# Dividing eight PSUM banks between scores and v/o tiles: four and two in place of three and three

## What was changed

Scores use four banks (0, 1, 2, 7) in turn in place of three, and TensorE waits for the maxima of four slots back instead of three. The jobs use two banks (5, 6) in place of three, and a job waits for the reading of the job two back instead of three back. The number and the order of the instructions on each engine stay.

```diff
+        def score_bank(n):
+            return bank[(0, 1, 2, 7)[n % 4]]
+
         def job_bank(b, job):
-            return bank[5 + (JOB_BASE[b] + JOBS[b].index(job)) % 3]
+            return bank[5 + (JOB_BASE[b] + JOBS[b].index(job)) % 2]
...
-                            ins = dve.tensor_tensor_reduce(out=exps(n)[:, c0:c1], in0=bank[n % 3][:, c0:c1],
+                            ins = dve.tensor_tensor_reduce(out=exps(n)[:, c0:c1], in0=score_bank(n)[:, c0:c1],
...
             def bank_free(b, job):
 
                 k = JOBS[b].index(job)
-                if k < 3:
+                if k < 2:
                     return
-                kind, c, i = JOBS[b][k - 3]
+                kind, c, i = JOBS[b][k - 2]
...
-                        wait(pe, s_raw, n - 2)
-                        triple(bank[n % 3], qt[:, 0, h, i * P:(i + 1) * P], qt[:, 1, h, i * P:(i + 1) * P],
+                        wait(pe, s_raw, n - 3)
+                        triple(score_bank(n), qt[:, 0, h, i * P:(i + 1) * P], qt[:, 1, h, i * P:(i + 1) * P],
```

## The program it belongs to

```python
x = x + xattn(layernorm(x), ctx_2048, ...)
    # xattn, B=4, S=512, DIM=512, H=16, D=128, N_IMG=257:
    q     = rms_norm(x @ q_w + q_b, nq_s).reshape(B, S, H, D)
    k_txt = rms_norm(txt_ctx @ k_w + k_b, nkt_s);   v_txt = txt_ctx @ v_w + v_b
    k_img = rms_norm(img_ctx @ ki_w + ki_b, nki_s); v_img = img_ctx @ vi_w + vi_b
    out   = sdpa(q, k_txt, v_txt) + sdpa(q, k_img, v_img)
    return out.reshape(B, S, INNER) @ o_w + o_b
x = x + ffn(layernorm(x), w1, w2, w3)
    # ffn: bitlinear(silu(bitlinear(x, w1)) * bitlinear(x, w3), w2), hidden 1408
```

## The kernel as it stood

| what | us or share |
|---|---|
| median of 3 runs | 1282.86 (1282.04 to 1283.64) |
| profiled execution's own time | 1284.85 |
| its span | 1283.1 |
| TensorE (PE) busy | 1179.1, 92% |
| VectorE (DVE) busy | 1079.9, 84% |
| ScalarE (ACT) busy | 898.9, 70% |
| GpSimd (POOL) busy | 452.2, 35% |
| mean granted TensorE clock | 0.975 of full speed |

### One profiled run, no edit

One profiled execution on the slowest core, in us unless ns is written; L12 is line 12 of the kernel. 1 busy time (PEld: TensorE's weight loads), 2 busy tenths in 40 slices (PEclk: granted clock), 3 DMA queues, 4 the chain that ended last, 5 costly groups with the idle time before them and its releaser, 6 DMA issues.

```text
span 1283.1 us, 21041 instructions
## 1 busy us (share of the span) xinstructions
PE 1179.1 (92%) x6156; PEld 604.7 (47%) x6167; DVE 1079.9 (84%) x3019; ACT 898.9 (70%) x2024; POOL 452.2 (35%) x959
## 2 busy tenths in 40 slices
PE   4976279999999999999999999998999999999998
PEld 2455234444345844443448544443477444434443
DVE  6898578999759789999579699996697999967885
ACT  6999847877338767876387588771775888745774
POOL 0332104555214335554034255550231455542230
PEclk8988689999999999999999999999999999999999
DMA  9859577998595959998867599977767799794443
GB/s 351 307 196 374 217 292 152 189 216 163 107 287 165 287 174 235 186 202 156 219 220 249 198 201 190 213 155 171 248 180 256 201 194 195 159 262 140 111 109 97
DMA packets 404819, 263.80 MB, mean 206 GB/s; under 512 B 348225, under 2 KB 365249, under 8 KB 393442
## 3 DMA queue, kind: packets, MB, share of 16 engines
q1 hardware_dynamic: 404440, 262.39, 77.5%
q10 hardware_dynamic: 266, 0.08, 0.0%
HBM read 138.91 MB, written 36.86 MB: 137 GB/s over the span
## 4 chain that ended last, share of the span: by engine, by line
PE 39%; DVE 13%; issue 11%; ACT 5%; POOL 3%; DMA 1%; SPq 1%; DVEq 0%; ACTq 0%
PE psum L1791 10%; PE psum L1793 10%; PE psum L1792 10%; PE psum L2011 5%; DVE ring L1638 5%; ACT ring L1114 4%; PE psum L2021 3%; POOL snmax L881 2%; DVE ring L1622 2%; DMA pt<-ring 1%; DVE xres L1590 1%; DVE acc_q L1432 1%; DVE smax L1622 1%; SPq L764 1%; DVE ring L1279 0%
## 5 line engine op out<-in xcount | busy, mean ns | idle before, releaser
L1114 ACT ACTIVATE ring<-ring,snmax 128x257 f32<-128x257 f32 (+1 forms) x512 | 254.6, 499 | 122.0 <-POOL snmax L881 122.0
L1791 PE MATMUL psum<-xc,ws 128*128 128x255 f16 (+2 forms) x768 | 240.9, 314 | 30.6 <-ACT ring L1007 11.9
L1792 PE MATMUL psum<-xc,ws 128*128 128x255 f16 (+2 forms) x768 | 240.7, 313 | 0.0
L1793 PE MATMUL psum<-xc,ws 128*128 128x255 f16 (+2 forms) x768 | 240.6, 313 | 0.0
L1622 DVE CUSTOM_DVE_ANT_0 ring<-psum,rob,rq 128x257 f32<-128x257 f32 (+1 forms) x512 | 225.3, 479 | 2.6 <-PE psum L1793 2.6
L1638 DVE SCALAR_TENSOR_TENSOR ring<-ring,srp 128x257 f16<-128x257 f32 (+1 forms) x512 | 223.3, 481 | 0.3 <-ACT ring L1123 0.3
L881 POOL TENSOR_SCALAR snmax<-smax 128x2 f32<-128x2 f32 x256 | 85.3, 333 | 277.8 <-DVE smax L1622 277.8
L891 POOL TENSOR_SCALAR ring<-ring,srec 128x255 f16<-128x255 f32 x256 | 141.0, 551 | 25.3 <-DMA pt<-ring 1.2
L1123 ACT ACTIVATE ring<-ring,srp 128x257 f16<-128x257 f32 x256 | 127.7, 499 | 1.5 <-POOL srp L887 1.4
L1791 PEld LDWEIGHTS psum<-xc,ws 128*128 128x128 f16 x768 | 76.6, 100 | 72.5 <-issue 32.6
L1791 PE MATMUL psum<-pt,vt 128*128 128x512 f16 x256 | 97.6, 381 | 13.4 <-DMA pt<-ring 12.7
(11 more groups left out here) (256 smaller groups left out, 2437.6 us busy)
## 6 DMA issues: line engine op xcount, KB each, us to landing
ws<-w_split SPq DMA_DIRECT2D x50, 1024.0 KB, 6.8
ws<-w_split SPq DMA_DIRECT2D x60, 512.0 KB, 5.3
w_split<-ws SPq DMA_DIRECT2D x16, 1024.0 KB, 5.3
w_split<-pt SPq DMA_DIRECT2D x8, 1024.0 KB, 7.6
vt<-in_L_ffn_w_dram SPq DMA_DIRECT2D x8, 704.0 KB, 9.6
ffn_t<-vt SPq DMA_DIRECT2D x3, 1408.0 KB, 10.5
qt<-in_L_xattn_q_w_dram SPq DMA_DIRECT2D x8, 512.0 KB, 9.7
vt<-in_ctx_dram SPq DMA_DIRECT2D x4, 1024.0 KB, 6.0
```

The lines of the kernel that those rows point to most:

```text
L1114: e = act.activation(exps(n)[:, c0:c1], exps(n)[:, c0:c1], ACT.Exp, bias=snmax[:, n % 8, k:k + 1], accum_out=ssum[:, n % 8, k:k + 1])
L1791: pe.matmul(dst, lh, rh, start=first, stop=False)
L1792: pe.matmul(dst, lh, rl, start=False, stop=False)
L1793: return pe.matmul(dst, ll, rh, start=False, stop=last)
```

## On the chip

The kernel now needs 0.73% more time.

| | before | after |
|---|---|---|
| median, 6 runs each, us | 1283.01 (1281.71 to 1285.68) | 1293.11 (1290.33 to 1295.75) |
| ratio, with 95% interval | 1 | 1.0073 [1.0053, 1.0093] |
| span of the profiled execution, us | 1283.1 | 1291.8 |
| mean granted TensorE clock | 0.975 | 0.973 |

The head of the page after: busy time, share of the span and instructions of each engine. The work is that of before, and the busy times differ from it by 0.4% or less; what was added is waits.

The account below looks back on a forecast made before the run. VectorE was taken to bound the middle of each core stage. Job-pool waits of 2.3 + 1.0 + 1.0 + 2.9 + 0.6 + 0.4 summed to 8.2 us, taken as 7.3: 1290.2 us, range 1284.5 to 1294.5.

Parts of the forecast that it names:

- In the middle of a core VectorE is the limit, not the score banks: Middle of each core stage: VectorE busy 19.81 and 19.83 of 20 us; a fourth score bank gives it nothing to do earlier.
- The extra lead of TensorE is lost at the end of the stage: End of each stage: o tiles wait for late VectorE reads, losing the lead; opposite outcome about 1282 us, faster chance 0.07.
- The start of the first batch: First batch: v0,1 waits for the last-keys bank until 177.04, with the k norms behind it; about 2.3 us lost.
- v1,1 waiting for the second last-keys copy: First batch: v1,1, begun at 192.67, would wait for ScalarE's copy beginning at 193.58 and taking 0.68; about 1.0 us counted.
- o2,0 and o3,0 in the first batch: Near the first batch's end: both tiles wait for VectorE to read their banks; 1.0 us for o2,0, 2.9 for o3,0.
- The later batches: Second and third batches: o3,1 waits for a bank read, 0.3 us each; the last batch may lose 0.4 us.
- The 7.3 us taken in place of the sum of 8.2: Whole kernel: total loss lowered from 8.2 to 7.3 us, since some may fall into waits that exist already.

## Afterwards

### Why the prediction was right in direction and range, and where its sum was short

The kernel went from 1283.0 to 1293.1 us (ratio 1.0073 [1.0053, 1.0093]); 1290.2 was forecast. The main cause is the pool of two banks for the v and o tiles in the first batch. With that pool alone, and the scores on three banks as before, the kernel took 1292.7 us (1.0076). With the first batch left as it was, and the others on four score banks and two job banks, it took 1283.7 us (1.0003). In the traces the first batch ends 10.4 us later with the change, and that is the whole loss.

- **In the middle of a core VectorE is the limit, not the score banks.** Right as far as was tested. In 20 us windows VectorE was busy 19.8 us before and after. The waits of the weight loads for a score bank in the second core fell from 8.4 to 0.9 us, and nothing of it was gained there: that core took 166.7 us before, and 167.6 us both with the change and with the two job banks alone, its scores on three banks. A fourth score bank together with three job banks throughout was not tried, as there are eight banks in all.
- **The extra lead of TensorE is lost at the end of the stage.** Right for the second core: TensorE was 2.1 us ahead at the last score and then waited 2.08 us for the bank of o2,1. The bank is only one of two things that take it: with three job banks again in that part the wait moved on to the last head's values, which follow a transpose (4.18 us in place of 2.27). In the last core some 1.4 us may be left of it then, by two traces (165.3 and 165.2 us against 166.7); that was not isolated.
- **The start of the first batch, forecast 2.3 us.** Right in its mechanism, too small: 4.6 us. v0,1 had to wait for the last-keys bank, and the k norms came behind it. What was missed is the granted clock: after the 6.0 us of idle time it was 0.54 (177 to 182 us), near the lower level of 1.2 GHz, and the 12 matmuls of v0,1 took 4.8 us in place of 2.6. With 24 filler matmuls in the idle time the granted clock stayed at 1.00, v0,1 took 2.6 us, and the kernel 1289.2 us (1.0051 [1.0036, 1.0067], which overlaps the interval of the change, so the 2.2 us are shown by the traces and not by the time). The Trainium skill, in "TensorE: Matmul & The Clock Gate", section "Part 1: The HAM clock gate", says that activity releases the throttle and that the throttled state is the default; the trace agrees, since filler activity alone took the slow stretch away.
- **v1,1 waiting for the second last-keys copy, forecast 1.0 us.** It cost 1.7. In the kernel before, that copy ends 1.6 us behind the start of v1,1 (193.58 + 0.68 against 192.67); the prediction counted 1.0 of it and gave no reason. The copy came 4.7 us later than before (198.29 against 193.58), as the rest of the start did, so the whole 1.6 us remained. This term was not tested by a run of its own.
- **o2,0 and o3,0 in the first batch, forecast 1.0 and 2.9 us.** They measured 1.1 and 3.0. With three banks from the output jobs of group 2 on, in all batches, the kernel took 1287.7 us (1.0043 [1.0021, 1.0065]), 5.4 us less than with the change; in the trace the first batch got 3.9 us shorter.
- **The later batches, forecast 0.3, 0.3 and 0.4 us.** Too small to be told by time. In the traces the shift stays between 10.35 and 10.49 us from the second to the fourth batch's first projection. Within that the second core is 0.9 us longer than before and the head behind it 0.8 us shorter, and the third core is 1.95 us shorter and the head behind it 2.05 us longer. The last step, to the feed-forward part, gave 1.35 us back where 0.4 us of loss was forecast. The third and the fourth core of the kernel before each had a stretch of slow matmuls (at 875.6 and 1148.0 us) that the changed kernel's trace has not. The change was not shown to be behind that.
- **The 7.3 us taken in place of the sum of 8.2** allowed for waits that would swallow part. The first batch swallowed nothing: its four steps come to 10.5 us, forecast as 7.2. The mis-sized terms are the start (2.3 short) and v1,1 (0.7 short).

With both the first last-keys job in bank 7 and three job banks at the end, the kernel took 1283.0 us (0.9999 [0.9979, 1.0019]): the two places carry most of the loss. Not all of it: in that trace the first batch still ends 2.2 us later than before, with v1,1 waiting 2.17 us for the second last-keys copy, and shorter third and fourth cores make up for it, which no run explains in full. Moving the last-keys job alone gave 1290.6 us (1.0064 [1.0045, 1.0083]), 2.5 us less than with the change where the start had cost 4.6, and not clear of noise. Its trace shows why it is less: the next tile then waited 3.8 us for VectorE and met the lower clock in its turn, so the k norms were still 1.1 us late, and v1,1, held by the second last-keys copy, was 3.7 us late.

### What to carry to other kernels

A bank pool is sized by its worst stretch, not by the middle of the loop: look for the jobs that only one batch has, and for readers that stand late in their engine's order, and count each job's wait one step closer. A deeper buffer in front of an engine that is already full moves waits in the list and takes nothing from the time. Price a new TensorE wait with the slow matmuls that may follow it, not with its length alone, and ask whether anything late stands right behind them: behind the 6.0 us wait they cost 2.2 us, because the k norms came next; with the first batch left as it was, nine of them behind a 2.8 us wait cost about 0.2 us, because the k norms would have waited there for VectorE (1.3 us in the kernel before).

### What the runs showed of the hardware

- TensorE's matmuls of 512 columns followed each other after 0.427 us behind the 6.0 us wait and after about 0.215 us where the granted clock was 1.00. The Trainium skill, "TensorE: Matmul & The Clock Gate", section "Wait — 56ns, not 53.3ns?", gives 426.7 and 215.7 ns for the two clock levels; the trace agrees.
- The same wait is not always followed by the same loss. Behind the 4.77 us ahead of o3,0 stood 8 slow matmuls with the change and 14 with the last-keys job moved. A 2.1 us wait ahead of the second batch's o2,1 was followed by none with the change and by 8 with the last-keys job moved. The same page of the Trainium skill, section "Part 1: The HAM clock gate", says that the number of slow matmuls at a kernel's start varies between runs of the same kernel. These traces show such a spread in the middle of a kernel, though between two kernels and not between runs of one.
- Filling a wait with matmuls that nobody needs gave back 2.2 us of matmul time at that place, though it put work into the engine.
- A tile whose store was issued at 191.79 us was next written at 198.29. In eight traces that distance was 6.1 to 6.7 us, and it shows as idle time of ScalarE without a named releaser. That the store is behind it is read from the program.
